# One B row of a Mamba scan made on the chip, three loads put in another order, and a weight scaling moved from ScalarE to VectorE

## The chip, the cores and the metric

The kernel runs on the 8 cores of one Trainium2 chip, one program on each, with no traffic between them. Two cores share one sequence of a batch of four: each computes the first stages for all 256 tokens of its sequence and the last ones for its own 128. The metric is the device time of the slowest core in microseconds (us).

The engines have short names in the profile: PE (TensorE matmul), PEld (its weight loads), DVE (VectorE), ACT (ScalarE), POOL (GpSimd), SP (SyncE, which issues all DMAs here). They run their own instruction streams and meet at semaphores.

## The reference, cut to what matters

Six residual blocks, each followed by a layer norm: a Mamba block, token-routed experts, a "thought" block (four small MLP steps on the last token, then a gated broadcast), an SSD block, cross attention and a mixture of experts. Three of them matter here.

```
# Mamba, d = 512 channels, S = 16 states, 256 tokens
x_dbl = silu(conv(x @ W_in)) @ W_x ; dt_in, B, C = split(x_dbl)
dt = softplus(dt_in @ W_dt + b_dt)
for n in 16:  h_n[t] = exp(dt[t]*A_n) * h_n[t-1] + dt[t]*u[t]*B[t, n]
y = sum_n h_n * C[:, n] + u*D ; out = (y * silu(z)) @ W_out

# thought: 4 times  t = layer_norm(thought); thought += gelu(t @ d1 + b1) @ d2 + b2

# SSD: 64 heads of 64, chunks of 32 tokens
normed = norm_w * (yg * rsqrt(mean(yg*yg) + eps)) ; out = normed @ out_proj.T
```

## The kernel before, in words

**Mamba (`stage_mamba`).** Channels lie on the partitions as 4 tiles of 128 (MC = 4) by 256 tokens. DVE's `tensor_tensor_scan` runs the recurrence for one state n over all 4 tiles (1,024 columns) at a time, n = 0 to 15. Each scan needs its decay `exp(dt*A_n)`, which ACT writes into PSUM (two banks, used in turn), and its drive `dt*u*B_n`. The B and C rows come out of a product with 32 partitions (`bc`), so one row must be spread over 128 partitions. SP stores `bc` to DRAM and loads B rows back with the partition broadcast, in pieces of 1, 3, 4, 4 and 4 rows (`PIECES`), then three C rows (`FAR`: 4, 7, 10) in three more loads. The other C rows are spread by PE, as a product of a broadcast identity column with `bc`. Drive 0 is made by DVE in two halves of two tiles, between the halves of dt and dt*u; drives 1 to 15 are made by POOL. POOL also multiplies the three far states with their C rows (`read_far_out`); DVE does it for the others (`read_out`).

**Filler work in Mamba.** The thought block's weights d1 and d2 are split into three bfloat16 parts ahead of time, in 4 pieces each. ACT casts a first part (`first_made`) after its decays of round n, POOL subtracts it (`take_first`) after drives 4, 5, 7 and 8, ACT casts a second part, POOL makes the third. ACT waits for d1 (`thought_up.wait`) in round 0 and for d2 (`thought_down.wait`) in round 4 (`SUMS_FROM`).

**SP's order in Mamba.** x, W_in in pieces, small tables, W_x, W_dt, the z half of W_in, `thought_small`, `thought_up` (1 MB); then it waits for `bc`, stores it, waits for the store, and issues the B pieces, the C rows, `thought_down` (1 MB), ids, positions, W_out, x by tokens, and the weights of later stages.

**Thought (`stage_thought`).** A serial chain between PE, DVE and ACT. DVE's first act is to wait for POOL's rotary tables (`rope.made`, 8 products), since its small tiles may lie where the tables' scratch lay; that the third parts of d2 are there follows from the same wait, as POOL makes them first.

**SSD (`stage_ssd`).** 16 steps of 256 features, in a software pipeline: in step i, PE projects x and z of step i, turns the hidden part of i-1, multiplies the chunks of i-1 and adds the output product of i-2. From step 6 on (`WHOLE_STEPS`) the projection weights are split into two parts: ACT makes the high parts (`make_w_hi`), POOL the low part for x and DVE that for z (`make_w_lo`). The output weights come in a ring of three; ACT multiplies each pair of 128x256 tiles with `norm_w` (L1878) before PE uses it. In every odd step up to 11 DVE makes the chunk sums (`segments`), which ACT takes the exponential of in the even step after.

Of the kernel before, what the change touches and what calls it, by code (L numbers as in the profile page):

```python
# [21 lines left out]
ALU = mybir.AluOpType  # L22
ACT = mybir.ActivationFunctionType
# [349 lines left out]
SM_COLS = dict(conv_w=MC * 3, conv_b=MC, b_dt=MC, a_log=MC * MS, d=MC)  # L373
PIECES = (0, 1, 4, 8, 12, 16)
FAR = (4, 7, 10)
# [3 lines left out]
def stage_mamba(nc, sh, io):  # L379


    with ExitStack() as ctx:
        def sb(name, shape, dt=F32):
# [26 lines left out]
        bc_mm, dt_in_mm, dt_in_ready, bc_ready, bc_stored = (s("m_" + n) for n in (  # L410
            "bc_mm", "dt_in_mm", "dt_in_ready", "bc_ready", "bc_stored"))
        dt_mm, dt_positive, abs_made, log_done, dt_ready, dtu_ready = (s("m_" + n) for n in (
            "dt_mm", "dt_positive", "abs_made", "log_done", "dt_ready", "dtu_ready"))
# [23 lines left out]
        def piece_at(q):  # L437

            i, j = divmod(q, PARTED)
            return (th.d1, th.d2)[i], slice(j * cut, (j + 1) * cut)  # L440
# [11 lines left out]

        DECAY, Y, BC, DT_IN, Z, C = 0, MC, MC, MC + 1, MC + 2, MC + 2
        HALVES = [slice(0, MC // 2), slice(MC // 2, MC)]
        half_bank = lambda bank, m: psum[:, bank + m // 2, m % 2 * TOK:(m % 2 + 1) * TOK]
        decay_bank = lambda n: DECAY + 2 * (n % 2)
        block = Programs()

        def drive_by(eng, n, part=slice(0, MC)):
            shape = [P, part.stop - part.start, TOK]  # L460
            return eng.tensor_tensor(drive[:, n % SLOTS, part, :], dtu[:, part, :], b_all[:, n, :].unsqueeze(1).broadcast_to(shape),  # L461
                                     ALU.mult)

        @block.sync
        def _(sp):
# [13 lines left out]
            sh.thought_small.load(sp, io)  # L479
            sh.thought_up.load(sp, io)  # L480
            sp.wait_ge(bc_ready, 1)
# [4 lines left out]
            for j, n in enumerate(FAR):  # L486
                sp.dma_start(c_far(j), bc_dram[MS + n, :].partition_broadcast(P)).then_inc(c_far_loaded, 16)
            sh.thought_down.load(sp, io)
            sh.ids.load(sp, io)
# [8 lines left out]
        def _(pool):  # L498
# [27 lines left out]
            for n in range(1, MS):  # L526
                pool.wait_ge(b_loaded[sum(n >= end for end in PIECES[1:])], 16)
                if n >= SLOTS:
                    pool.wait_ge(scan_done, n - SLOTS + 1)
                drive_by(pool, n).then_inc(drive_ready, 1)  # L530
                if n - 2 in FAR:
                    read_far_out(n - 2)
                elif n in TAKEN:
                    take_first(TAKEN.index(n))
# [16 lines left out]

        sh.split_late = split_late

        @block.tensor
        def _(pe):
# [27 lines left out]
            pe.wait_ge(wdt_loaded, 16)  # L583
            for m in range(MC):
                pe.matmul(psum[:, m, 0:TOK], w_dt[:, m * P:(m + 1) * P], dt_in[:, :], start=True, stop=True).then_inc(dt_mm, 1)
            pe.wait_ge(diag_made, MC)
            pe.wait_ge(bc_ready, 1)
            for m in range(MC):
# [47 lines left out]
        def _(act):  # L636
# [33 lines left out]

            for n in range(MS):
                if n >= 2:
                    act.wait_ge(scan_done, n - 1)
                for m in range(MC):
                    if n == 0 and m % (MC // 2) == 0:
                        act.wait_ge(dt_ready, m // (MC // 2) + 1)
                    a = act.activation(half_bank(decay_bank(n), m)[:, 1:TOK], dt[:, m, 1:TOK], ACT.Exp, scale=neg_a[:, m, n:n + 1])  # L677
                a.then_inc(decay_ready, 1)
                if n == 0:

                    for h, part in enumerate(HALVES):
                        act.wait_ge(gate_mm, h + 1)
                        act.activation(gate[:, part, :].rearrange("p m n -> p (m n)"), psum[:, Z + h, :], ACT.Copy).then_inc(z_kept, 1)
                if n == 0:
                    sh.thought_up.wait(act)
                if n == SUMS_FROM:
                    sh.thought_down.wait(act)
                if n < 2 * PARTED:
                    w, piece = piece_at(n)
                    act.activation(w.parts[0][:, piece], w.rest[:, piece], ACT.Copy).then_inc(first_made, 1)  # L690
                if SUMS_FROM <= n < SUMS_FROM + HO:
                    c = n - SUMS_FROM
                    act.activation(soft[:, c % MC, :], th.d2_w[:, c, :], ACT.Identity, accum_out=th.d2_mean[:, c:c + 1]).then_inc(sums_made, 1)
                if SECOND_FROM <= n < SECOND_FROM + PARTED:
                    make_second(n - SECOND_FROM)
# [13 lines left out]
        def _(v):  # L709
# [26 lines left out]
            v.wait_ge(dt_positive, MC)  # L736
            v.memset(psum[:, DECAY:DECAY + 4, 0:2 * TOK:TOK], 0.0).then_inc(resets_made, 1)
            for h, part in enumerate(HALVES):
# [4 lines left out]
                v.wait_ge(dtu_ready, h + 1)  # L743
                v.wait_ge(b_loaded[0], 16)
                link.mark(drive_by(v, 0, part))
            link.wait()
            flat = lambda tile, slot: tile[:, slot, :, :].rearrange("p m n -> p (m n)")

# [442 lines left out]
def stage_thought(nc, sh, io):  # L1191
# [9 lines left out]
    with sh.thought_ctx as ctx:  # L1201
# [4 lines left out]
        col, small = a.col, a.small  # L1206
        gate, mixed = sb("f_gate", [P, NT, DM]), sb("f_mixed", [P, NT, DM])
        thought = sb("f_thought", [P, KC])
        cen, sq, u, biased = (sb("f_" + n, [P, KC]) for n in ("cen", "sq", "u", "biased"))
# [29 lines left out]
        def _(pe):  # L1239
# [37 lines left out]
            for i in range(K_STEPS):  # L1277
# [7 lines left out]
                pe.wait_ge(dot_ready, i + 1)  # L1285
                sums(step_mean, dot[:, :]).then_inc(means_mm, 1)
                pe.wait_ge(hid_ready, i + 1)
                column_product(pe, triples(psum, DOWN, KC), a.d2, hid_parts, KC, HC).then_inc(down_mm, 1)
# [12 lines left out]
        def _(act):  # L1301
# [3 lines left out]
            for i in range(K_STEPS):  # L1305
# [6 lines left out]
                if i < K_STEPS - 1:  # L1312
                    sh.bring_in(act, ROOT)
            sh.bring_in(act, ACT.Sigmoid)
            act.wait_ge(gate_mm, NT)
            act.activation(gate[:, :, :].rearrange("p t n -> p (t n)"), psum[:, GATE, :], ACT.Sigmoid).then_inc(gate_ready, 1)
# [10 lines left out]
        def _(v):  # L1327
# [14 lines left out]

            v.wait_ge(sh.rope.made, 8)
            v.wait_ge(sh.kv_hi_made, 1)
# [167 lines left out]
def stage_ssd(nc, sh, io):  # L1512
# [16 lines left out]
    with sh.ssd_ctx as ctx:  # L1529
# [291 lines left out]
        def _(act):  # L1821
# [39 lines left out]
            def step(i, exists):  # L1861
# [4 lines left out]
                if exists(1):  # L1866
# [6 lines left out]
                    if is_split(i + 1):  # L1873
                        make_w_hi(i + 1, 0)
                    q = (i - 1) % RING_OUT
                    act.wait_ge(out_loaded[q], 16 * ((i - 1) // RING_OUT) + 16)
                    for f in range(2):
                        act.activation(w_out[:, q, f, :], w_out[:, q, f, :], ACT.Copy,  # L1878
                                       scale=k.norm_w[:, 2 * (i - 1) + f:2 * (i - 1) + f + 1]).then_inc(w_scaled, 1)
                if exists(2):  # L1880
# [121 lines left out]
        def _(v):  # L2002
# [46 lines left out]
            def step(i, exists):  # L2049
# [16 lines left out]
                if is_split(i + 1):  # L2066
                    make_w_lo(v, i + 1, 1)
                for r in at(i, 2 * STEPS - 1):
                    segments(r)
# [707 lines left out]
```

## Time and profile before

| what | us |
|---|---|
| median of 3 runs (406.54 to 407.35) | 406.99 |
| the profiled execution, its own time | 407.06 |
| its span on the slowest core (core 0), first to last instruction | 405.3 |
| spans of the eight cores | 399.1 to 405.3 |
| busy on core 0: PE / DVE / ACT / POOL | 352.7 / 265.7 / 267.9 / 177.9 |

The time outside the span is 407.06 - 405.3 = 1.8 us. Busy shares are means over stages that have different limits, so the stages are read one by one. In the rows, a line of a timeline is: start in us, length in us, engine, source line, operation, output<-inputs, shapes, count, and in brackets the engine's idle time before it and what ended it. L461 is line 461 of the kernel.

### The profile page before, as it was taken

The numbers are of one execution on the slowest core, as the hardware profiler recorded it, in microseconds if no ns is written. First come the engines' busy times: TensorE is split into PE (matmuls) and PEld (weight loads), VectorE is DVE, ScalarE is ACT, GpSimd is POOL, SyncE is SP. The second block draws the span as 40 slices with busy tenths as digits, with TensorE's granted clock in tenths as the row PEclk, the third lists the DMA queues.
The fourth block names the chain that finished last, engine by engine and source line by source line (L and its number), as shares of the span: only waits on it lengthen the run. The fifth ranks groups of instructions, "written<-read, shape, count | busy, mean of one in ns | idle before, by whom it ended". The sixth has DMA issues, their size and how long they took to land.

```text
span 405.3 us, 6748 instructions; the slowest of 8 cores (399.1 to 405.3 us)
## 1 busy us (share of the span) xinstructions
PE 352.7 (87%) x2292; PEld 272.6 (67%) x2292; DVE 265.7 (66%) x675; ACT 267.9 (66%) x575; POOL 177.9 (44%) x158
## 2 busy tenths in 40 slices
PE   7948878889799748889998999879999799999993
PEld 6623222388678537777897887769787589977772
DVE  1679989978555647995687867745367784424212
ACT  3766975455154547757989889797537689984222
POOL 0059999919600035876549567662205431000000
PEclk9977989999855659999999999999999999999998
DMA  6498800008920015672645745633009850000000
GB/s 164 144 213 276 282 4 1 0 2 235 322 91 2 2 59 155 128 159 60 133 102 180 150 78 134 113 88 88 2 1 290 228 125 2 0 2 0 2 1 13
DMA packets 32679, 40.84 MB, mean 101 GB/s; under 512 B 20364, under 2 KB 22700, under 8 KB 31533
## 3 DMA queue, kind: packets, MB, share of 16 engines
q1 hardware_dynamic: 32645, 40.41, 38.7%
q8 instruction: 18, 0.29, 0.3%
q14 instruction: 16, 0.13, 0.1%
HBM read 38.09 MB, written 0.21 MB: 95 GB/s over the span
## 4 chain that ended last, share of the span: by engine, by line
PE 37%; ACT 11%; DVE 6%; issue 4%; DMA 2%; SPq 2%; POOL 1%; DVEq 0%; ACTq 0%; POOLq 0%
PE psum L1675 5%; PE psum L2248 4%; PE psum L2558 4%; PE psum L1757 3%; ACT L237 3%; PE psum L188 3%; PE psum L190 2%; PE psum L189 2%; PE psum L2576 2%; PE psum L1745 2%; PE psum L2238 2%; DVE s_acc L2011 2%; PE psum L2201 2%; PE psum L2255 1%; PE psum L244 1%
## 5 line engine op out<-in xcount | busy, mean ns | idle before, releaser
L237 ACT ACT_TABLE_LOAD x38 | 48.8, 1283 | 1.5 <-PEq L2768 0.8
L2011 DVE SCALAR_TENSOR_TENSOR s_acc<-psum,s_conv,s_acc 128x255 f32<-128x255 f32 (+2 forms) x96 | 38.8, 474 | 15.9 <-ACT s_acc L1828 15.9
L461 POOL TENSOR_TENSOR m_drive<-m_dtu,m_b_all 128x1024 f32<-128x1024 f32 x15 | 35.5, 2383 | 23.6 <-DVE m_dtu L742 23.6
L758 DVE TENSOR_TENSOR_SCAN m_state<-psum,m_drive 128x1024 f32<-128x1024 f32 x16 | 36.4, 2283 | 2.5 <-POOL m_drive L461 1.9
L608 PE MATMUL psum<-m_read,ident 128*128 128x512 f32 x52 | 27.9, 666 | 8.5 <-DVE m_read L770 8.4
L677 ACT ACTIVATE psum<-m_dt,m_a 128x255 f32<-128x255 f32 x64 | 26.7, 462 | 11.7 <-DVE m_state L758 8.5
L1757 PE MATMUL psum<-s_ring_out,s_yg 128*128 128x256 f32 x128 | 32.1, 396 | 1.3 <-DVE s_yg L2056 1.3
L1757 PEld LDWEIGHTS psum<-s_ring_out,s_yg 128*128 128x128 f32 x128 | 24.5, 198 | 4.8 <-ACT s_ring_out L1878 1.2
L1967 POOL TENSOR_TENSOR s_sq_sum<-s_sq_sum,s_sq 128x512 f32<-128x512 f32 x15 | 19.2, 1278 | 16.4 <-ACT s_sq L1884 16.3
L608 PEld LDWEIGHTS psum<-m_read,ident 128*128 128x128 f32 x52 | 9.9, 208 | 22.6 <-DVE m_read L770 13.5
L1936 POOL TENSOR_TENSOR s_d_eye<-s_d,s_eye_c 128x512 f32<-128x512 f32 x4 | 5.5, 1385 | 40.4 <-POOLq L2682 40.4
L1675 PE MATMUL psum<-x_feat,s_ring_in 128*128 128x256 f32 x96 | 22.7, 382 | 0.0
L1828 ACT ACTIVATE s_acc<-psum,s_conv 128x256 f32<-128x256 f32 x32 | 16.3, 560 | 8.7 <-PE psum L190 5.3
L1591 POOL TENSOR_TENSOR s_w_x<-s_ring_in,s_w_x 128x512 fp32r<-128x512 f32 x10 | 12.8, 1280 | 20.4 <-ACT s_w_x L1859 20.4
L1745 PE MATMUL psum<-s_mat,s_hid 128*64 128x128 f32 x256 | 18.3, 281 | 2.8 <-DMA s_mat<-s_comp 1.8
L2011 DVE SCALAR_TENSOR_TENSOR s_bc<-psum,s_conv,s_bc 128x255 f32<-128x255 f32 (+2 forms) x48 | 19.4, 473 | 0.0
L1675 PEld LDWEIGHTS psum<-x_feat,s_ring_in 128*128 128x128 f32 x96 | 17.7, 190 | 2.5 <-issue 0.3
L1745 PEld LDWEIGHTS psum<-s_mat,s_hid 128*64 128x64 f32 x256 | 14.5, 136 | 6.9 <-issue 4.3
L2450 DVE TENSOR_REDUCE a_neg_max<-psum 128x1 f32<-128x512 f32 x16 | 11.0, 687 | 9.1 <-PE psum L190 9.1
L1675 PE MATMUL psum<-x_feat,s_w_bc 128*128 128x256 f32 x64 | 16.5, 403 | 0.0
L2558 PE MATMUL psum<-x_w_gu,own_feat 128*128 128x352 f32 x48 | 15.8, 460 | 0.0
L2541 POOL IOTA x_expert<- 128x8 int32 x1 | 0.1, 135 | 35.5 <-ACT own_feat L352 35.5
(385 smaller groups left out, 1044.3 us busy)
## 6 DMA issues: line engine op xcount, KB each, us to landing
s_ring_in<-in_s_w_in SPq DMA_DIRECT2D x32, 256.0 KB, 4.9
x_w_gu<-in_x_w_gu SPq DMA_DIRECT2D x1, 4224.0 KB
s_ring_out<-in_s_w_out SPq DMA_DIRECT2D x16, 256.0 KB, 5.2
x_w_dn<-in_x_w_dn SPq DMA_DIRECT2D x1, 2112.0 KB
f_d_w<-in_f_d_w SPq DMA_DIRECT2D x2, 1024.0 KB, 12.1
s_w_bc<-in_s_w_bc SPq DMA_DIRECT2D x1, 2048.0 KB, 10.4
a_w_q<-in_a_w_q SPq DMA_DIRECT2D x1, 2048.0 KB, 15.9
a_w_o<-in_a_w_o SPq DMA_DIRECT2D x1, 2048.0 KB, 21.9
```

The source lines that it names most:

```text
L237: act.add_instruction(mybir.InstLoadActFuncSet(name=self.nc.get_next_instruction_name(), act_func_set_id=TABLE_OF[function]))
L461: return eng.tensor_tensor(drive[:, n % SLOTS, part, :], dtu[:, part, :], b_all[:, n, :].unsqueeze(1).broadcast_to(shape), ALU.mult)
L608: mm = pe.matmul(psum[:, Y + h, :], sh.ident[:, :], src.rearrange("p m n -> p (m n)"), start=False, stop=n == MS - 1, skip_group_check=True)
L677: a = act.activation(half_bank(decay_bank(n), m)[:, 1:TOK], dt[:, m, 1:TOK], ACT.Exp, scale=neg_a[:, m, n:n + 1])
L758: v.tensor_tensor_scan(flat(state, n % SLOTS), decay, flat(drive, n % SLOTS), 0.0, ALU.mult, ALU.add).then_inc(scan_done, 1)
L1675: mm = pe.matmul(bank(b)[:, f, :], weights(f, c), x.feat[:, c, :], start=c == 0, stop=c == KC - 1)
L1745: mm = pe.matmul(bank(Y0 + i % 2)[h * SP:(h + 1) * SP, f, t * P:(t + 1) * P], hid[:, i % 2, t, f * P + h * SP:f * P + (h + 1) * SP], mat[: ...
L1757: mm = pe.matmul(bank(OUT)[:, t, :], yg[:, i % 2, f, t * P:(t + 1) * P], w_out[:, i % RING_OUT, f, :], start=i == 0 and t == 0 and f == 0, ...
L1828: act.activation(dst[:, f, :], bank(b)[:, f, :], ACT.Identity, bias=w[:, SK:SK + 1], scale=w[:, SK - 1:SK]).then_inc(done, 1)
L1967: pool.tensor_tensor(sq_sum[:, :, :], sq_sum[:, :, :], sq[:, i % 2], ALU.add).then_inc(sq_added, 1)
L2011: ins = v.scalar_tensor_tensor(out=dst[:, f, back:SEQ], in0=bank(b)[:, f, 0:SEQ - back], scalar=k.conv[:, row, SK - 1 - back:SK - back], i ...
L2558: mm = pe.matmul(psum[:, GU + e % RING, 0:2 * IM], x.feat[:, c, :], w_gu[:, e, c, :], start=c == 0, stop=c == KC - 1)
```

## The change

1. Mamba's B row 0 is no longer loaded. PE spreads it into PSUM (`first_b`, the free half of bank 2) between the second and third of its dt products, and DVE makes drive 0 from there. `PIECES` begins at row 1. As `first_b` lies where round 1's decays go, DVE clears that pair of banks after drive 0, and ACT's decays of round 1 wait for it (`first_driven`).
2. SP issues `thought_up` behind the B pieces and C rows instead of ahead of the wait for `bc`. ACT's wait for it moves from round 0 to round 2, and its 8 first parts from rounds 0 to 7 to rounds 2 to 9.
3. Thought: 128 columns (`f_apart`) keep the small tiles off the tables' scratch, DVE no longer waits for the tables (ACT does, ahead of the gate's sigmoid), and PE waits for the third parts ahead of its first d2 product.
4. SSD: the scaling of the output weights moves from ACT's step (behind its high part of x) to DVE's step (behind its low part of z, ahead of `segments`).

```diff
-PIECES = (0, 1, 4, 8, 12, 16)
+PIECES = (1, 4, 8, 12, 16)
...
+        first_b = psum[:, MC // 2, TOK:2 * TOK]
...
-        def drive_by(eng, n, part=slice(0, MC)):
+        def drive_by(eng, n, row, part=slice(0, MC)):
...
             sh.thought_small.load(sp, io)
-            sh.thought_up.load(sp, io)
             sp.wait_ge(bc_ready, 1)
...
                 sp.dma_start(c_far(j), bc_dram[MS + n, :].partition_broadcast(P)).then_inc(c_far_loaded, 16)
+            sh.thought_up.load(sp, io)
             sh.thought_down.load(sp, io)
...
             for m in range(MC):
+                if m == MC // 2:
+                    pe.wait_ge(const_made, 3)
+                    pe.wait_ge(bc_ready, 1)
+                    pe.matmul(first_b, sh.ident[0:2 * MS, 0:1].broadcast_to([2 * MS, P]), bc[:, :], start=True, stop=True).then_inc(b_mm, 1)
                 pe.matmul(psum[:, m, 0:TOK], w_dt[:, m * P:(m + 1) * P], dt_in[:, :], start=True, stop=True).then_inc(dt_mm, 1)
             pe.wait_ge(diag_made, MC)
-            pe.wait_ge(bc_ready, 1)
...
             for n in range(MS):
+                if n == 1:
+                    act.wait_ge(first_driven, 1)
...
-                if n == 0:
+                if n == 2:
                     sh.thought_up.wait(act)
...
-                if n < 2 * PARTED:
-                    w, piece = piece_at(n)
+                if 2 <= n < 2 + 2 * PARTED:
+                    w, piece = piece_at(n - 2)
...
-            v.memset(psum[:, DECAY:DECAY + 4, 0:2 * TOK:TOK], 0.0).then_inc(resets_made, 1)
+            v.memset(psum[:, DECAY:DECAY + 2, 0:2 * TOK:TOK], 0.0).then_inc(resets_made, 1)
...
-                v.wait_ge(b_loaded[0], 16)
-                link.mark(drive_by(v, 0, part))
+                v.wait_ge(b_mm, 1)
+                link.mark(drive_by(v, 0, first_b, part))
             link.wait()
+            v.memset(psum[:, decay_bank(1):decay_bank(1) + 2, 0:2 * TOK:TOK], 0.0).then_inc(first_driven, 1)
+            v.wait_ge(first_driven, 1)
...
+        sb("f_apart", [P, 128])
...
+                if i == 0:
+                    sh.wait_thirds(pe)
                 pe.wait_ge(hid_ready, i + 1)
...
+            act.wait_ge(sh.rope.made, 8)
             act.wait_ge(gate_mm, NT)
...
-            v.wait_ge(sh.rope.made, 8)
             v.wait_ge(sh.kv_hi_made, 1)
...
-                    q = (i - 1) % RING_OUT
-                    act.wait_ge(out_loaded[q], 16 * ((i - 1) // RING_OUT) + 16)
-                    for f in range(2):
-                        act.activation(w_out[:, q, f, :], w_out[:, q, f, :], ACT.Copy,
-                                       scale=k.norm_w[:, 2 * (i - 1) + f:2 * (i - 1) + f + 1]).then_inc(w_scaled, 1)
...
                     make_w_lo(v, i + 1, 1)
+                if exists(1):
+                    q = (i - 1) % RING_OUT
+                    v.wait_ge(out_loaded[q], 16 * ((i - 1) // RING_OUT) + 16)
+                    for f in range(2):
+                        v.tensor_scalar(w_out[:, q, f, :], w_out[:, q, f, :], k.norm_w[:, 2 * (i - 1) + f:2 * (i - 1) + f + 1], None,
+                                        ALU.mult).then_inc(w_scaled, 1)
                 for r in at(i, 2 * STEPS - 1):
                     segments(r)
```

## Rows read from the trace of the kernel before

**Rows 1.** The cores' view: span and mean granted TensorE clock of two cores.
```profile
core 0: 405.3 us, clock 0.915
...
core 3: 399.3 us, clock 0.926
```

**Rows 2.** The timeline of DVE on core 0, 18 to 60 us.
```profile
23.20 0.69 DVE L461 TENSOR_TENSOR m_drive<-m_dtu,m_b_all 128x512 f32<-128x512 f32 x1 [2.11 <-DMA m_b_all<-m_bc_dram]
...
25.98 2.29 DVE L758 TENSOR_TENSOR_SCAN m_state<-psum,m_drive 128x1024 f32<-128x1024 f32 x1
...
35.13 2.28 DVE L758 TENSOR_TENSOR_SCAN m_state<-psum,m_drive 128x1024 f32<-128x1024 f32 x1
...
58.11 2.29 DVE L758 TENSOR_TENSOR_SCAN m_state<-psum,m_drive 128x1024 f32<-128x1024 f32 x1 [1.21 <-POOL m_drive L461]
```

**Rows 3.** The same timeline on core 3.
```profile
21.11 0.69 DVE L461 TENSOR_TENSOR m_drive<-m_dtu,m_b_all 128x512 f32<-128x512 f32 x1
...
23.89 2.29 DVE L758 TENSOR_TENSOR_SCAN m_state<-psum,m_drive 128x1024 f32<-128x1024 f32 x1
```

**Rows 4.** POOL's timeline on core 0, 20 to 110 us.
```profile
25.30 9.77 POOL L461 TENSOR_TENSOR m_drive<-m_dtu,m_b_all 128x1024 f32<-128x1024 f32 x4 [23.62 <-DVE m_dtu L742]
35.03 1.16 POOL L512 TENSOR_TENSOR f_d_w<-f_d_w,f_d_part 128x512 f32<-128x512 f32 x1
...
41.89 2.35 POOL L522 TENSOR_TENSOR m_acc<-m_state,m_w_in 128x1024 f32<-128x1024 f32 x1
...
76.29 4.49 POOL L512 TENSOR_TENSOR f_d_w<-f_d_w,f_d_part 128x512 f32<-128x512 f32 x4
```

**Rows 5.** Busy time by stretch, core 0; the fifth number with a count is POOL's.
```profile
50.00:80.50 30.50, 24.04 (x51) 9.28 (x52) 28.30 (x18) 18.41 (x43) 30.50 (x18) 0.94 0.01 3
```

**Rows 6.** ACT's timeline on core 0, 20 to 110 us.
```profile
38.16 0.63 ACT L690 ACTIVATE f_d_part<-f_d_w 128x512 bf16<-128x512 f32 x1 [2.35 <-DMA f_d_w<-in_f_d_w]
...
39.09 1.65 ACT L677 ACTIVATE psum<-m_dt,m_a 128x255 f32<-128x255 f32 x4
```

**Rows 7.** Busy time by stretch, core 0; last columns: granted clock, DMA share, GB/s.
```profile
17.00:21.00 4.00, 4.00 (x20) 3.53 (x19) 2.71 (x7) 3.81 (x9) 0.00 (x0) 1.00 0.25 62
21.00:27.00 6.00, 2.60 (x11) 1.88 (x10) 3.78 (x6) 2.82 (x7) 1.70 (x1) 0.90 1.04 284
27.00:31.00 4.00, 1.03 (x3) 0.31 (x1) 3.77 (x3) 4.00 (x10) 4.00 (x3) 0.50 0.95 96
31.00:35.00 4.00, 3.04 (x4) 1.18 (x4) 4.00 (x3) 3.11 (x9) 4.00 (x2) 0.50 0.97 306
```

**Rows 8.** The timeline of all engines on core 0, 104 to 109 us.
```profile
105.87 0.58 PE L1056 MATMUL psum<-x_feat,ones 128*128 128x1 f32 x4 [0.57 <-ACT x_feat L352]
...
107.71 0.16 DVE L1330 SCALAR_TENSOR_TENSOR f_cen<-psum,x_feat 128x2 f32<-128x2 f32 x1 [1.49 <-POOL r_k_cos L878]
```

**Rows 9.** ACT's timeline in two SSD steps (7 and 8), core 0.
```profile
220.94 0.91 ACT L1878 ACTIVATE s_ring_out<-s_ring_out,s_norm_w 128x256 f32<-128x256 f32 x2
...
222.26 0.62 ACT L1889 ACTIVATE s_acc<-s_acc 128x512 f32<-128x512 f32 x1
...
229.62 0.63 ACT L1889 ACTIVATE s_acc<-s_acc 128x512 f32<-128x512 f32 x1 [0.26 <-DVE s_acc L2011]
```

**Rows 10.** DVE's timeline in the same two steps, core 0.
```profile
219.56 2.43 DVE L2011 SCALAR_TENSOR_TENSOR s_acc<-psum,s_conv,s_acc 128x255 f32<-128x255 f32 x6 [2.74 <-ACT s_acc L1828]
...
223.92 0.69 DVE L1591 TENSOR_TENSOR s_w_z<-s_ring_in,s_w_z 128x512 fp32r<-128x512 f32 x1 [1.10 <-ACT s_w_z L1859]
...
231.84 1.43 DVE L1591 TENSOR_TENSOR s_w_z<-s_ring_in,s_w_z 128x512 fp32r<-128x512 f32 x1
```

**Rows 11.** POOL's timeline in the same two steps, core 0.
```profile
228.12 1.28 POOL L1591 TENSOR_TENSOR s_w_x<-s_ring_in,s_w_x 128x512 fp32r<-128x512 f32 x1 [4.38 <-ACT s_w_x L1859]
```

**Rows 12.** DVE's timeline on core 0, 0 to 100 us: two tensor-by-scalar lines.
```profile
78.48 2.45 DVE L943 TENSOR_SCALAR e_mask<-token_ids 128x256 f32<-128x256 int32 x1
80.85 0.69 DVE L945 TENSOR_SCALAR e_at_least<-token_ids 128x256 f32<-128x256 int32 x3
```

More of the change, by code:

```diff
@@ L411, in stage_mamba @@
             "bc_mm", "dt_in_mm", "dt_in_ready", "bc_ready", "bc_stored"))
+        b_mm, first_driven = s("m_b_mm"), s("m_first_driven")
         dt_mm, dt_positive, abs_made, log_done, dt_ready, dtu_ready = (s("m_" + n) for n in (
@@ L457, in stage_mamba @@
         block = Programs()
-        def drive_by(eng, n, part=slice(0, MC)):
+        def drive_by(eng, n, row, part=slice(0, MC)):
             shape = [P, part.stop - part.start, TOK]
-            return eng.tensor_tensor(drive[:, n % SLOTS, part, :], dtu[:, part, :], b_all[:, n, :].unsqueeze(1).broadcast_to(shape),
-                                     ALU.mult)
+            return eng.tensor_tensor(drive[:, n % SLOTS, part, :], dtu[:, part, :], row.unsqueeze(1).broadcast_to(shape), ALU.mult)
         @block.sync
@@ L529, in _ @@
                     pool.wait_ge(scan_done, n - SLOTS + 1)
-                drive_by(pool, n).then_inc(drive_ready, 1)
+                drive_by(pool, n, b_all[:, n, :]).then_inc(drive_ready, 1)
                 if n - 2 in FAR:
@@ L550, in split_late @@
             pool.wait_ge(ctx_lo_made, 1)
-        sh.split_late = split_late
+        sh.split_late, sh.wait_thirds = split_late, lambda eng: eng.wait_ge(third_made, 2 * PARTED)
         @block.tensor
```

## The prediction

> **What bounds the kernel now.** I read the cores' view first: the spans run from 399.3 to 405.3 us, core 0 is the slowest, and the clock differs little [rows 1]. Core 0's execution took 407.06 us, so 1.8 us lie outside its span. No engine is full over the whole span, so the three stages that the diff touches are read by their timelines, each for the wait that ends last in it.
>
> *Mamba's start.* DVE's timeline shows it: drive 0 waits 2.11 us for B row 0, and scan 0 begins at 25.98 [rows 2]. Core 3 shows the same stage without that wait: its row came sooner, its drive 0 began at 21.11 and its scan 0 at 23.89 [rows 3], both 2.1 us ahead of core 0. So the wait is on the path.
>
> *Mamba's middle.* From its first drive at 25.30 POOL has no gap: drives, the first takes and far reads run on end [rows 4], and in the stretch 50 to 80.5 it is busy for all 30.50 us [rows 5]. Scans wait for its drives, 1.21 us before the one at 58.11 [rows 2]. So POOL sets this stage's end, and what delays POOL once delays Mamba. ACT is delayed too, by 2.35 us until the load of d2 has landed, at 38.16 [rows 6], but that is round 4, and POOL still had first parts of d1 to take.
>
> *The transfers.* By stretch, the loads move 62 GB/s at 17 to 21 us, 284 at 21 to 27, 96 at 27 to 31 and 306 at 31 to 35 [rows 7]. The slow third stretch moved 96 x 4.00 = 384 KB, which is the three C rows of 128 KB in their place in the queue, so one such row costs 4.00 / 3 = 1.33 us.
>
> *Thought.* DVE's first product of the serial chain waits 1.49 us for POOL's tables, until 107.71, while PE's sums were done at 105.87 + 0.58 = 106.45 [rows 8].
>
> *SSD.* ACT and DVE wait for each other: the silu of `s_acc` at 222.26 follows a convolution that DVE ends at 219.56 + 2.43 = 221.99, and that at 229.62 waits for DVE outright [rows 9, 10].
>
> **The change, part by part.**
>
> *Row 0 by PE.* Removed: DVE's wait of 2.11 us. Added: one matmul between dt products, of which PE does 20 in the 4 us there [rows 7] and whose successors are not asked for yet, and a clearing of eight columns, under 0.1 us by its size. Both cost nothing in the sum; uncovered, they would cost under 1 us. The gain is capped at 2.1 us by core 3.
>
> *The load of d1 moved.* It goes from before the store of `bc` to behind the 15 remaining B rows and three C rows. That is just where d2 stood, with one row fewer ahead of it. d2 landed at 38.16. One row at the C rows' price makes it 38.16 - 1.33 = 36.8; if the row had been free, 38.2. At the other end the whole slow first stretch goes with it: its 62 x 4.00 = 248 KB at 284 GB/s need 0.87 us instead of 4.00, so 38.16 - 3.13 = 35.0. I take 36.5, near the row's price and a little toward the lower end, since row 0 was that stretch's main transfer. Call this landing T.
>
> What waits for T: ACT stands in round 2 ahead of piece 0, with the decays of round 3 behind it. Piece 0 takes 0.63 (0.5 to the next instruction), the four decays 1.65 [rows 6], so scan 3 begins at T + 2.2 instead of 35.13 [rows 2]: with T = 36.5, 3.6 us later. The scans find 1.21 us again in front of the scan at 58.11, so DVE alone would end some 2.4 later at most. POOL: in place of its take at 35.03 it takes piece 0 at T + 0.6, and from that take to the far read at 41.89 it has 6.86 us of work [rows 4]; that makes T + 7.5. The far read also needs scan 4, which ends at T + 2.2 + 3.3 + 2.3 = T + 7.8 (3.3 from scan to scan, 2.3 its length). So the far read comes at about T + 7.9 and Mamba's shift is T + 7.9 - 41.9 = T - 34.0, but not less than -2.1. At T = 36.5 it is **+2.5 us**: the gain at the start is spent, and more, on a wait in round 2. Bounds +1.0 and +4.2. The 2.35 us wait for d2 in round 4 goes or shrinks at no gain, as ACT is late already; d2 lands some 3.5 us behind d1 (1 MB at 306 GB/s), and is asked for two rounds on. Everything behind it in the queue moves by some 3 us, and its first users stand behind Mamba's end.
>
> *Thought.* The chain could start at 106.5 instead of 107.71: **-1.2 us**, bounds 0 (another wait, such as the mean's) and -1.5. What ACT then waits for, the tables, is long done at the gate.
>
> *SSD.* ACT loses 0.91 us per step, 0.79 as the spacing to the next instruction [rows 9]; but its silu cannot come before DVE's convolution, so 222.26 - 221.99 = 0.27 is all that the even step gives, and the odd step, where it waits for DVE already, gives nothing. DVE gains two scalings. The nearest row is three tensor-by-scalar products in 0.69 us, one 0.28 with 0.2 spacing, so a pair takes 0.41 [rows 12]; the dearest of the size, 2.45 us, ran beside POOL. Where DVE is ahead, a pair is hidden by its idle time, 2.74 us before 219.56 [rows 10]. In the odd steps with segments it is not: from 223.92 the low part, the pair, segments, products and the convolution that the silu at 229.62 waits for run on end. There a pair of steps changes by +0.41 - 0.27 = +0.14, four times, in steps 5, 7, 9 and 11, which have both the low part and segments: **+0.6 us**. Bounds: -3.2 if each of four scalings on ACT counts in full (4 x 0.79), +1.9 if ACT's 0.27 is lost and the pair takes 0.48.
>
> Would POOL slow the scalings? `make_w_lo` took 1.43 instead of 0.69 at 231.84 [rows 10], with POOL at work; but in the odd step, where it matters, POOL is idle for 4.38 us up to 228.12 [rows 11], which covers 223.92 + 0.7 to + 1.2. A rule speaks against the change here: by the Trainium skill, SBUF — State Buffer, "Who interferes with whom", tensor-by-scalar operations that engage a two-port mode and GpSimd's instructions exclude each other for a whole instruction. The row of 2.45 us beside 0.28 agrees with that [rows 12]; by the rule the pairs would be delayed only where POOL runs, so here the sum would stay.
>
> *Sum.* +2.5 - 1.2 + 0.6 = +1.9; 407.06 + 1.9 = 408.96. The profiled execution stands 0.07 above the median of 406.99, so I forecast **408.9 us**.
>
> **The rivals.**
>
> A, *the queue drains faster* (faster): the C rows too move at 284 GB/s, as they need no longer follow a slow start. 384 KB then take 1.35 instead of 4.00, so T = 35.0 - 2.65 = 32.4, Mamba -1.6, sum -1.6 - 1.2 + 0.6 = -2.2, 404.8 us. It decides from T below 33.8. For it: core 3's row landed 2 us sooner in the same code [rows 3]. Against: 96 GB/s stands in the middle of the queue, not at its start [rows 7].
>
> B, *ACT is SSD's bound* (faster): -3.2 in place of +0.6, sum -1.9, 405.1 us. For: the scaling sits on ACT's unbroken run before the silu. Against: 0.27 and the wait at 229.62 [rows 9].
>
> C, *near cancelling*: T about 34.0, halfway between the lower bound and A (from 33.8 to 35.4 the sum stays within 0.8 us), Mamba 0, sum -0.6, 406.4 us. Mamba's change does nothing there that shows.
>
> D, *scalings locked by POOL* (slower): each pair in four odd steps waits like the row at 231.84, 0.74 longer, +3.0 on the sum: 411.9 us. It decides if POOL's work slips into DVE's run after 223.92. Against: 4.38 us idle [rows 11].
>
> **How the numbers follow.** A measurement of this kernel can tell 0.2%, 0.8 us. Forecast 0.48, A 0.13, B 0.13, C 0.20, D 0.06. Faster are A and B, 0.26; same is C, 0.20; slower the forecast and D, 0.54. The forecast's own range, from T = 35.4 to 38.2, is 407.8 to 410.6. The range for 8 in 10 takes in A and B and leaves out most of D and the far ends of the SSD bounds: 404.6 to 411.2.
>
> **What would show it.** Start: scan 0 near 24 on core 0 and no wait for row 0. Load: ACT's first `L690`-like piece after a DMA wait of several us in round 2, at T; T is the number on which the sign hangs, and 34.6 is where the sum turns (34.6 - 34.0 - 1.2 + 0.6 = 0). POOL: a gap before its first take, and the far read of state 4 at T + 7.9. Thought: the gap of 1.49 gone, the next product at 106.5 plus the shift. SSD: the period of two steps longer by 0.1; the pair at 0.41 without a neighbour on POOL. The prediction is wrong if T lies below 33.8, if the silu of even steps comes 0.8 earlier, or if DVE's pair takes over 1 us in odd steps.

## The result and the profile after

The changed kernel takes 411.8 us at the median of the three executions that count (411.56 to 412.08) against 407.1 before: a ratio of 1.012, 95% interval 1.010 to 1.014. It is slower by 4.7 us; forecast was slower, by 1.9 us, with 411.2 us as the upper end. Executions in which one die ran at a lower clock throughout are left out here and below, so some kernels have few timed runs.

The time is that of the slowest core, and it scatters by some us. The mean of the eight spans is steadier, and carries the comparisons below: 402.1 us before (49 executions in three sets, whose means lie within 0.1 us), 406.8 after (seven executions, two sets). It still scatters by 0.8 us from one execution of the kernel before to the next, so a mean of two executions is known to some 0.6 us and one of five to some 0.4.

The cores' view of the profiled execution (own time 411.77 us):

```profile
core 0: 408.9 us, clock 0.908
...
core 4: 410.0 us, clock 0.909
...
core 7: 402.8 us, clock 0.928
```

Core 4 is the slowest now. DVE's timeline there answers to [rows 2]:

```profile
24.21 0.69 DVE L463 TENSOR_TENSOR m_drive<-m_dtu,psum 128x512 f32<-128x512 f32 x1
...
27.12 4.47 DVE L766 TENSOR_TENSOR_SCAN m_state<-psum,m_drive 128x1024 f32<-128x1024 f32 x2
...
32.62 2.28 DVE L766 TENSOR_TENSOR_SCAN m_state<-psum,m_drive 128x1024 f32<-128x1024 f32 x1
...
43.65 2.29 DVE L766 TENSOR_TENSOR_SCAN m_state<-psum,m_drive 128x1024 f32<-128x1024 f32 x1 [7.64 <-ACT psum L683]
```

Drive 0 follows dt*u without a wait; but scan 3, at 35.13 in [rows 2], stands at 43.65 behind 7.64 us of idle time. ACT's timeline on the same core says why, and answers to [rows 6]:

```profile
29.44 1.67 ACT L683 ACTIVATE psum<-m_dt,m_a 128x255 f32<-128x255 f32 x4 [0.48 <-DVE m_state L766]
41.43 0.63 ACT L696 ACTIVATE f_d_part<-f_d_w 128x512 bf16<-128x512 f32 x1 [10.32 <-DMA f_d_w<-in_f_d_w]
41.97 1.65 ACT L683 ACTIVATE psum<-m_dt,m_a 128x255 f32<-128x255 f32 x4
```

The 10.32 us are the wait for d1 in round 2, with the decays of round 3 behind it. POOL's timeline, against [rows 4]:

```profile
26.31 9.26 POOL L463 TENSOR_TENSOR m_drive<-m_dtu,m_b_all 128x1024 f32<-128x1024 f32 x4 [24.63 <-DVE m_dtu L748]
42.14 1.15 POOL L513 TENSOR_TENSOR f_d_w<-f_d_w,f_d_part 128x512 f32<-128x512 f32 x1 [6.57 <-ACT f_d_part L696]
...
49.33 2.35 POOL L523 TENSOR_TENSOR m_acc<-m_state,m_w_in 128x1024 f32<-128x1024 f32 x1 [0.31 <-DVE m_state L766]
```

POOL, without a gap before, now has one of 6.57 us, and the far read of state 4 begins at 49.33 = 41.43 + 7.90. Core 7, the fastest, shows the same distance, first in ACT's timeline and then in POOL's:

```profile
34.13 0.63 ACT L696 ACTIVATE f_d_part<-f_d_w 128x512 bf16<-128x512 f32 x1 [7.06 <-DMA f_d_w<-in_f_d_w]
```

```profile
42.03 2.36 POOL L523 TENSOR_TENSOR m_acc<-m_state,m_w_in 128x1024 f32<-128x1024 f32 x1 [0.30 <-DVE m_state L766]
```

All eight cores give 7.9 us, with T from 34.1 to 41.4 and a mean of 36.8. In the thought stage (all engines, core 4, against [rows 8]) the wait for the tables is gone:

```profile
113.33 0.58 PE L1064 MATMUL psum<-x_feat,ones 128*128 128x1 f32 x4 [0.56 <-ACT x_feat L352]
...
114.01 0.16 DVE L1342 SCALAR_TENSOR_TENSOR f_cen<-psum,x_feat 128x2 f32<-128x2 f32 x1 [0.33 <-PE psum L1064]
```

In SSD, DVE's timeline on core 4 (against [rows 10]) shows the pair of scalings in step 1 first, then in step 7 and in step 8:

```profile
179.16 1.79 DVE L2078 TENSOR_SCALAR s_ring_out<-s_ring_out,s_norm_w 128x256 f32<-128x256 f32 x2
...
229.58 0.61 DVE L2078 TENSOR_SCALAR s_ring_out<-s_ring_out,s_norm_w 128x256 f32<-128x256 f32 x2
...
232.72 2.42 DVE L2017 SCALAR_TENSOR_TENSOR s_acc<-psum,s_conv,s_acc 128x255 f32<-128x255 f32 x6
...
238.40 0.61 DVE L2078 TENSOR_SCALAR s_ring_out<-s_ring_out,s_norm_w 128x256 f32<-128x256 f32 x2
```

A pair without a neighbour on POOL holds DVE for 0.52 us (229.58 to 230.10, where the segments start); in step 1 it took 1.79, in step 3 1.49. The pair of step 3, and then POOL's timeline on the same core in steps 1 and 3:

```profile
195.82 1.49 DVE L2078 TENSOR_SCALAR s_ring_out<-s_ring_out,s_norm_w 128x256 f32<-128x256 f32 x2
```

```profile
179.70 2.15 POOL L1942 TENSOR_TENSOR s_d_eye<-s_d,s_eye_c 128x512 f32<-128x512 f32 x2
...
195.64 1.27 POOL L1973 TENSOR_TENSOR s_sq_sum<-s_sq_sum,s_sq 128x512 f32<-128x512 f32 x1
```

POOL had work during both pairs. ACT's silu waits for the convolution in both kinds of step now (ACT's timeline, core 4, against [rows 9]):

```profile
227.30 0.63 ACT L1895 ACTIVATE s_acc<-s_acc 128x512 f32<-128x512 f32 x1 [0.45 <-DVE s_acc L2017]
...
235.17 0.63 ACT L1895 ACTIVATE s_acc<-s_acc 128x512 f32<-128x512 f32 x1 [1.33 <-DVE s_acc L2017]
```

By stretch, in us, as means over the eight cores of one profiled execution of each kernel (marks: the start of `e_x_own` on DVE, of `f_cen`, and of the 16 silus of `s_acc` on ACT):

| stretch | before | after | difference |
|---|---|---|---|
| start to `e_x_own` (Mamba) | 89.9 | 92.9 | +3.0 |
| to `f_cen` (experts, into thought) | 17.61 | 16.46 | -1.15 |
| to the first silu | 59.2 | 59.1 | -0.1 |
| first to fifth silu | 29.1 | 29.6 | +0.5 |
| fifth to thirteenth | 65.4 | 66.3 | +0.9 |
| thirteenth to the end | 141.4 | 142.2 | +0.8 |

The differences add up to 4.0 us, the difference of the mean spans of these two executions (402.65 and 406.6 us); over all executions it is 4.7.

### The profile page after: what moved, and what is told of

Its sections match the earlier page's. It is cut to its first block, busy times and chain, and to the rows that moved or that the text cites. A ratio compares the mean times of both kernels' runs of the same rounds, so it can differ in the third digit from the quotient of the medians.

```text
span 410.0 us, 6754 instructions; the slowest of 8 cores (402.8 to 410.0 us)
## 1 busy us (share of the span) xinstructions
PE 356.4 (87%) x2294; PEld 272.0 (66%) x2294; DVE 275.2 (67%) x708; ACT 255.7 (62%) x543; POOL 176.2 (43%) x158
## 4 chain that ended last, share of the span: by engine, by line
PE 29%; DVE 14%; ACT 10%; issue 5%; SPq 2%; DMA 1%; POOL 1%; DVEq 0%; ACTq 0%; POOLq 0%
DVE s_acc L2017 5%; PE psum L2570 3%; ACT L237 3%; PE psum L2260 3%; PE psum L1768 2%; PE psum L1686 2%; PE psum L2588 2%; PE psum L188 2%; PE psum L189 2%; PE psum L190 2%; PE psum L2213 2%; ACT s_gate L1899 1%; PE psum L2250 1%; PE psum L2267 1%; DVE s_yg L2062 1%
## 5 line engine op out<-in xcount | busy, mean ns | idle before, releaser
L612 PE MATMUL psum<-m_read,ident 128*128 128x512 f32 x52 | 32.3, 757 | 13.7 <-DVE m_read L778 13.6
L612 PEld LDWEIGHTS psum<-m_read,ident 128*128 128x128 f32 x52 | 11.0, 230 | 28.4 <-DVE m_read L778 17.5
L1942 POOL TENSOR_TENSOR s_d_eye<-s_d,s_eye_c 128x512 f32<-128x512 f32 x4 | 4.2, 1069 | 38.6 <-POOLq L2694 38.6
L1895 ACT ACTIVATE s_acc<-s_acc 128x512 f32<-128x512 f32 x16 | 10.1, 630 | 15.3 <-DVE s_acc L2017 15.3
L1686 PEld LDWEIGHTS psum<-x_feat,s_ring_in 128*128 128x128 f32 x96 | 17.7, 190 | 2.5 <-issue 0.3
L1686 PE MATMUL psum<-x_feat,s_w_bc 128*128 128x256 f32 x64 | 16.4, 402 | 0.0
## 6 DMA issues: line engine op xcount, KB each, us to landing
a_w_q<-in_a_w_q SPq DMA_DIRECT2D x1, 2048.0 KB, 16.2
```

Of the source, the lines that this page charges most:

```text
L612: mm = pe.matmul(psum[:, Y + h, :], sh.ident[:, :], src.rearrange("p m n -> p (m n)"), start=False, stop=n == MS - 1, skip_group_check=True)
L1686: mm = pe.matmul(bank(b)[:, f, :], weights(f, c), x.feat[:, c, :], start=c == 0, stop=c == KC - 1)
```

## The experiments

**Each part undone or alone.** The load put back:

```diff
             sh.thought_small.load(sp, io)
+            sh.thought_up.load(sp, io)
             sp.wait_ge(bc_ready, 1)
...
-            sh.thought_up.load(sp, io)
             sh.thought_down.load(sp, io)
```

> The load of d1 is issued ahead of the wait for bc again; everything else is as after the change. Theory L (the late load makes the loss): on all eight cores of the changed kernel the far read of state 4 began 7.9 us after that load's end (34.1 to 41.4 us), so with the load early Mamba ends about 2.1 us earlier than before the change and 5 to 7 us earlier than after it, and the time is 407.1 - 2.1 - 1.2 + 1.6 = 405.4 us. Theory S (the scalings on VectorE make most of the loss): the time stays above 409.

Measured: ratio to before 0.9991 (0.9950 to 1.0032); mean span 402.1 us, 4.7 below the changed kernel. Mamba's end is 87.8 us, 5.1 below the changed kernel's mean and 2.1 below before. Theory L holds for the load; its time, 405.4, was missed by about 1 us (406.5, mean over five executions).

The scaling put back on ScalarE, with the load late:

```diff
+                    for f in range(2):
+                        act.activation(w_out[:, q, f, :], w_out[:, q, f, :], ACT.Copy,
+                                       scale=k.norm_w[:, 2 * (i - 1) + f:2 * (i - 1) + f + 1]).then_inc(w_scaled, 1)
...
-                    for f in range(2):
-                        v.tensor_scalar(w_out[:, q, f, :], w_out[:, q, f, :], k.norm_w[:, 2 * (i - 1) + f:2 * (i - 1) + f + 1], None,
-                                        ALU.mult).then_inc(w_scaled, 1)
```

> The scaling of SSD's output weights is back on ScalarE; the load stays late. Theory L: the stretch of SSD from the first to the thirteenth silu goes from 104.7 back to about 103.2 us, so 411.9 - 1.6 = 410.3 us. Theory S: back to 407 or below.

Measured: ratio 1.0032 (0.9998 to 1.0066), a mean of 408.5 us; mean span 404.7, 2.1 below the changed kernel, which is more than the 1.6 expected. The stretch from the fifth to the thirteenth silu takes 65.5 us, as before the change. Mamba ends at 93.1 us, so the load's loss stands untouched by this.

Both put back, which leaves row 0 and the thought stage:

> Load early and scaling on ScalarE: what is left of the change is B row 0 by TensorE and the waits of the thought stage. Theory L: 407.1 - 2.1 - 1.2 = 403.8 us. Rival R (the slowest core is made slow by something else at the start, such as a lower granted clock, and the 2.1 us of row 0 do not show in the slowest core): 405.5 to 406.

Measured: no time that counts; on four cores of its profiled execution, at granted clocks of 0.92 to 0.93, Mamba ended at 87.7 us and `f_cen` followed 16.46 later, the gains at the places that theory L names. A second run of the same kernel:

> Row 0 by TensorE and the thought stage's waits alone (load of d1 early, scaling on ScalarE), once more, since its first runs were nearly all disturbed. Theory L: 2.1 us from Mamba's start and 1.15 us from the thought stage on every core, so 407.1 - 3.3 = 403.8 us. Rival G (part is given back, by falls of the granted clock that put about 1.4 us on a core at a time): 405 to 406 us.

Measured: 404.0 and 404.7 us, mean span 400.0 us, 2.1 below before. That is too few executions for an interval. Mamba and thought gain 1.7 + 1.15 = 2.8 us in its profile (Mamba's end 88.2); some 0.7 does not arrive in the mean span, which is about the uncertainty of two executions. The measured time lies between L and G, nearer L.

The scaling alone, on the kernel before:

```diff
                 if is_split(i + 1):
                     make_w_lo(v, i + 1, 1)
+                if exists(1):
+                    q = (i - 1) % RING_OUT
+                    v.wait_ge(out_loaded[q], 16 * ((i - 1) // RING_OUT) + 16)
+                    for f in range(2):
+                        v.tensor_scalar(w_out[:, q, f, :], w_out[:, q, f, :], k.norm_w[:, 2 * (i - 1) + f:2 * (i - 1) + f + 1], None,
+                                        ALU.mult).then_inc(w_scaled, 1)
```

> The kernel before, with only the scaling moved to VectorE. If the pair costs what the trace after shows (silu to silu 104.7 instead of a median of 103.2 us): 407.1 + 1.5 = 408.6 us. If it costs what I forecast (+0.14 in four pairs of steps): 407.7 us. Theory S: above 410.

Measured: ratio 1.0025 (1.0007 to 1.0044), 408.1 us as the mean of 11 executions; mean span 403.9, +1.8. From the first to the fifth silu it takes 29.6 us, from the fifth to the thirteenth 66.3, just as in the changed kernel: by the stretches and the mean span the price is the trace's, not the one forecast. The time alone cannot tell them apart, as its interval of +0.3 to +1.8 us takes in both.

The four combinations fit together. Mean spans, in us:

| | scaling on ACT | scaling on DVE |
|---|---|---|
| load early | 400.0 | 402.1 |
| load late | 404.7 | 406.8 |

The late load costs 4.7 us in either column, the scaling 2.1 in either row; from the 402.1 before, row 0 and the thought stage give 2.1. That both agree to the tenth is luck: the 400.0 rests on two executions.

**The place in the queue as a dose.** The load between the B pieces and the C rows:

```diff
+            sh.thought_up.load(sp, io)
             for j, n in enumerate(FAR):
                 sp.dma_start(c_far(j), bc_dram[MS + n, :].partition_broadcast(P)).then_inc(c_far_loaded, 16)
-            sh.thought_up.load(sp, io)
```

> After the change, but the load of d1 is issued between the B pieces and the three C rows. Theory L (the load's end T sets Mamba, far read of state 4 at T + 7.9): the three C rows took 4.0 us in the trace of before, so T comes 4 us earlier, 31 to 36 us over the cores in place of 34.1 to 41.4, and Mamba's end (the start of e_x_own) falls from a mean of 92.9 to about 88.9 us; the time goes from 411.9 to 408 us. Rival W (it is not the place in the queue; the cores' transfers are slow in this stretch whatever stands ahead): T and the time stay where they are, 411 to 412.

Measured: ratio 1.0012 (0.9987 to 1.0038), mean span 402.8; T from 30.9 to 34.4 us, Mamba's end 89.0 against 88.9 expected. ACT's and POOL's timelines on core 4 (here T = 32.42, the far read at 40.33, 7.91 later):

```profile
32.42 0.63 ACT L696 ACTIVATE f_d_part<-f_d_w 128x512 bf16<-128x512 f32 x1 [4.65 <-DMA f_d_w<-in_f_d_w]
```

```profile
40.33 2.36 POOL L523 TENSOR_TENSOR m_acc<-m_state,m_w_in 128x1024 f32<-128x1024 f32 x1 [0.31 <-DVE m_state L766]
```

Busy time by stretch on that core (last column: GB/s) shows the slow stretch behind d1 now:

```profile
24.00:29.00 5.00, 0.82 (x4) 0.29 (x2) 5.00 (x3) 3.29 (x9) 5.00 (x3) 0.90 0.90 270
29.00:32.00 3.00, 2.58 (x3) 1.17 (x4) 3.00 (x3) 0.00 (x0) 3.00 (x2) 0.50 1.04 124
```

Rival W is out: the 384 KB of single rows ahead of the load are worth 3.6 to 4.0 us (T is 32.8 as a mean, 36.8 and 36.4 in the two profiled executions of the changed kernel), and Mamba's end follows T one to one. Why single rows move so slowly is not shown.

**The wait covered, the load left late.**

```diff
-                if n == 2:
+                if n == 6:
                     sh.thought_up.wait(act)
-                if 2 <= n < 2 + 2 * PARTED:
+                if 6 <= n < 6 + 2 * PARTED:
...
-        SUMS_FROM, SECOND_FROM = 4, 8
-        TAKEN = (4, 5, 7, 8)
+        SUMS_FROM, SECOND_FROM = 8, 12
+        TAKEN = (8, 10, 11, 13)
```

> After the change, with the load of d1 in its late place, but ScalarE waits for it in round 6 in place of 2 (d2: round 8), and GpSimd takes its first four pieces after drives 8, 10, 11 and 13 in place of 4, 5, 7 and 8. Theory L (what costs is the wait in round 2, not the place of the load): the stall is covered up to T of some 42 us, Mamba's end falls from a mean of 92.9 to 88 us, and the time from 411.9 to 406.5 us. Rival P (GpSimd has no slack, so pieces taken later end later): the gap ahead of its first take stays idle, its work ends 4 to 5 us later, and Mamba's end stays at 91 to 93 us.

Measured: 406.9 and 408.2 us, mean span 403.7. No core waits for d1 any more, and the far read comes at 37.9 to 39.3 us. Of the late load's 4.7 us, 3.1 come back. But Mamba ends at 90.2 us, between L and P. DVE's and PE's timelines on core 3, and PE's in the kernel with the load put back (last fence), show where 3.3 us went on that core (Mamba's end is 90.8 us there, and 87.5 with the load put back):

```profile
76.62 3.32 DVE L951 TENSOR_SCALAR e_mask<-token_ids 128x256 f32<-128x256 int32 x1
```

```profile
81.28 5.38 PE L622 MATMUL psum<-m_w_out,m_gate 128*128 128x256 f32 x16 [2.16 <-DVE m_gate L790]
```

```profile
79.71 3.69 PE L622 MATMUL psum<-m_w_out,m_gate 128*128 128x256 f32 x16 [1.16 <-DVE m_gate L790]
```

POOL's last pieces end at 79.8 us, 1.6 later than with the load put back; DVE's mask operation is held until then (3.32 us, 2.45 in [rows 12]); so the gate comes later, PE stands idle for 2.16 in place of 1.16 us, and its output product runs slower. Busy time by stretch on core 3 gives the clock behind that, 0.50, the lower of its two levels (1.2 GHz):

```profile
83.00:86.00 3.00, 3.00 (x8) 2.33 (x7) 0.55 (x2) 0.55 (x1) 0.00 (x0) 0.50 0.00 0
```

**The scaling elsewhere.** On DVE in even steps alone (on row 0, the thought stage and the early load):

```diff
+                    if i % 2:
+                        q = (i - 1) % RING_OUT
+                        act.wait_ge(out_loaded[q], 16 * ((i - 1) // RING_OUT) + 16)
...
+                if exists(1) and i % 2 == 0:
+                    q = (i - 1) % RING_OUT
+                    v.wait_ge(out_loaded[q], 16 * ((i - 1) // RING_OUT) + 16)
```

> Row 0 by TensorE and the thought stage as after the change, the load of d1 early, and the scaling of the output weights on VectorE in even steps alone, on ScalarE in odd ones. If DVE's pair costs only where DVE is on the chain (odd steps) and ACT's relief of 0.24 us is real in even steps, the stretch from the fifth to the thirteenth silu is 65.4 - 4 x 0.24 = 64.4 us (before 65.4, after 66.3), and the time is 1 us below that of the same kernel with the scaling on ScalarE, about 403 us. Rival: the scaling on DVE costs wherever it stands, 65.8 us or more.

Measured: ratio 0.9891 (0.9848 to 0.9934), the fastest kernel of the study at 403.6 us. But the stretch from the fifth to the thirteenth silu takes 65.45 us: neither gain nor loss. My expectation, like the prediction, paired the wrong steps: the silu at 222.26 that follows ACT's scaling [rows 9] is step 7's, an odd one, as is DVE's pair on the chain; in step 6 the two about cancel, and in the even steps behind it both are hidden. Step 4 is another matter. ACT's timeline on core 3, the fourth and fifth silu here, and then in the same kernel with the scaling on ACT:

```profile
185.18 0.62 ACT L1902 ACTIVATE s_acc<-s_acc 128x512 f32<-128x512 f32 x1
...
191.66 0.63 ACT L1902 ACTIVATE s_acc<-s_acc 128x512 f32<-128x512 f32 x1
```

```profile
186.50 0.62 ACT L1900 ACTIVATE s_acc<-s_acc 128x512 f32<-128x512 f32 x1
...
193.53 0.62 ACT L1900 ACTIVATE s_acc<-s_acc 128x512 f32<-128x512 f32 x1
```

The distance is 6.48 us in place of 7.02, and so on every core: there ACT's relief counts. Most of the kernel's gain is still that of row 0 and the thought stage. Its mean span, 398.9 us, is 1.1 below that of the kernel with the scaling on ACT (400.0), but three and two executions do not settle how much of that is the scaling's.

On DVE from step 5 on, in odd steps ahead of the low part of z:

```diff
+                if exists(1) and i >= 5 and i % 2:
+                    scale_out(i)
                 if is_split(i + 1):
                     make_w_lo(v, i + 1, 1)
+                if exists(1) and i >= 5 and i % 2 == 0:
+                    scale_out(i)
```

> Row 0 by TensorE and the thought stage as after the change, the load of d1 early; the scaling on ScalarE up to step 4, from step 5 on VectorE, in odd steps ahead of the low part of z (where VectorE stood idle for 1.10 us) and in even steps behind it. ScalarE's relief and VectorE's pair belong to the same odd step, which is why the alternating kernel gave nothing. If the pair fits the gap: the stretch from the fifth to the thirteenth silu falls from 65.4 to 65.4 - 4 x 0.24 = 64.4 us. If GpSimd's low part of x, which runs in that gap, holds the pair up (pair 1.4 us or more in place of 0.5): 65.4 to 66.5 us, no gain.

Measured: ratio 0.9954 (0.9922 to 0.9985), mean span 400.6; the stretch from the fifth to the thirteenth silu takes 65.7 us, which is the second case of the expectation. DVE's timeline on core 3, then POOL's:

```profile
218.35 1.30 DVE L2051 TENSOR_SCALAR s_ring_out<-s_ring_out,s_norm_w 128x256 f32<-128x256 f32 x2
```

```profile
217.94 1.29 POOL L1980 TENSOR_TENSOR s_sq_sum<-s_sq_sum,s_sq 128x512 f32<-128x512 f32 x1
```

POOL's operation ends at 219.23, and the pair, 0.5 elsewhere, takes 1.30. The gap was idle on DVE but not on POOL.

**The changed kernel once more.**

> The changed kernel once more, for a second look at T, the end of the load of d1, on its eight cores. If the 41.4 us of its slowest core came from the low clock at its start (its store of bc was 3 us late), then in a look where no core falls in clock before the store, the latest T is about 38.5 us, the slowest core's Mamba ends at about 94.7 us (T + 56.1), and the mean of the cores' Mamba ends is again 92 to 93.5 us. If the spread is the load's own, the latest T is again above 40 us with every store at 15 to 16.5 us. In both cases the far read of state 4 stands at T + 7.9 on every core.

Measured: ratio 1.0131 (1.0085 to 1.0176), mean span 406.7, Mamba's end 92.6 us as a mean. A core fell in clock again (core 1, its store of `bc` at 18.89), so neither condition was met, and that core is again the slowest: T = 38.89, the far read at 46.79, Mamba's end 95.0. Its load ended 20.0 us behind the store, core 4's in the first profiled execution 22.4. The other stores stand at 15 to 17 us, so of core 4's 41.4 us about 3 go with the late store and about 2 with the load itself.

## Why the prediction was right in its way and wrong in its size

- **Row 0.** Right. Drive 0 has no wait, and with the load early Mamba ends 1.7 to 2.1 us sooner (88.2 and 87.8 against 89.9 us).
- **The load.** The mechanism was right to 0.1 us: far read at T + 7.9 on all 24 cores profiled with the load last, and on eight more with it ahead of the C rows. T was sized rightly too: 36.5 forecast, means of 36.8 and 36.4 in the two profiled executions. Mamba's shift was +3.0 for +2.5. The bound of 38.2 for T was too low for single cores: a core whose start runs at the lower clock stores `bc` up to 3 us late and hands that on, and in both executions such a core was the slowest.
- **Thought.** Right: -1.15 for -1.2.
- **SSD.** This is the step that failed: "+0.6 us", with +1.9 as its bound. It measured +1.8 alone and +2.1 beside the other parts in the mean span, and +1.4 in the stretches of the traces. From the fifth to the thirteenth silu the four pairs of steps lengthen by 0.9 us, 0.23 each as a mean where I had 0.14: the pair takes 0.52 for 0.41, and ACT gives back 0.23 for 0.27 (three pairs of steps lengthen by 0.3, the first hardly). I counted only steps 5 to 11 and looked for POOL only there; in steps 1 and 3, which have segments but no low part, POOL was at work and the pairs took 1.79 and 1.49. That is rival D's mechanism, in steps that I had not counted, and my own sign of being wrong, a pair of over 1 us in an odd step. The pair of step 1 makes the third silu late (8.4 us behind the second, 7.1 before), but not the fourth: from the second to the fourth it takes 16.2 us, 16.4 before. The pair of step 3 does count: from the fourth to the fifth it takes 7.8 us, 7.0 before. Together that leaves the +0.5 ahead of the fifth silu.
- **What is left over.** By the mean spans the change costs 2.8 us more than forecast (4.7 for 1.9). Of these, 1.5 belong to the scaling (2.1 for 0.6); 1.3 stand without it, in the kernel with the scaling on ACT (404.7 against 402.1, +2.6, where Mamba and thought were to make +1.3). Mamba explains 0.5 of them. So a second term failed: the rest of the kernel, which the prediction put at nothing without a reason. The terms as measured in the traces, +3.0 - 1.15 + 1.4, make +3.2 of +4.7. Some 0.7 is only the distance of the profiled executions from the mean of all. The other 0.8 lie behind the thirteenth silu: the changed kernel takes 142.2 and 142.7 us there in its two profiled executions, before 141.4. The last pairs of scalings fall there, too, but cost nothing of their own, as the best cores take 20.9 us to the sixteenth silu in both kernels; the code behind that silu is the same but for the last pair. In this part single cores lose 1.4 or 1.65 us at a time (20.9 or 22.3 us from the thirteenth to the sixteenth silu, 118.9 or 120.55 us from there on), and more of them do so in the changed kernel. Busy time by stretch shows a lower granted clock there; on core 0 of the changed kernel:

```profile
270.00:280.00 10.00, 7.64 (x53) 6.89 (x52) 4.87 (x12) 7.12 (x13) 6.27 (x5) 0.83 0.33 63
290.00:300.00 10.00, 9.27 (x56) 7.85 (x57) 3.64 (x20) 3.03 (x4) 1.26 (x1) 0.83 0.01 2
```

and on core 2 of the kernel before, a core without the loss:

```profile
270.00:280.00 10.00, 8.62 (x79) 7.66 (x75) 6.28 (x14) 7.91 (x16) 5.72 (x5) 1.00 0.46 108
...
290.00:300.00 10.00, 9.14 (x69) 8.70 (x70) 6.71 (x34) 3.01 (x15) 0.00 (x0) 1.00 0.01 2
```

Why more cores fall there in the changed kernel stays open; no run took that apart. The traces give a lead, not a cause. In the four profiled executions with the load late and the scaling on DVE throughout, the loss of 1.4 us stands on 21 of 32 cores and that of 1.65 or more on 30; in the four with the load early and the scaling wholly or partly on ACT, on 6 and 17 of 32. The mixed kernels lie between (5 and 6 of 8 with the load late, 7 and 11 of 16 with the scaling on DVE).

- **The rivals.** A and C would have needed T below 35.4 as a mean. B is refuted: the ACT relief is 0.23 us per pair of steps from the fifth silu on (9.07 to 8.84 us from the seventh to the eighth). D's place and price were off, its sign and mechanism were not. That its 411.9 us is the measured time is luck: it put 3.6 us on SSD, which cost 2.1, and the rest came from the late load and from parts that the change did not aim at.
- **The rule on port sharing** (the Trainium skill, SBUF — State Buffer, "Who interferes with whom") is borne out by the pairs: 0.52 us alone, 1.30 to 1.79 beside POOL. I had applied it to the four steps that I counted, and it held there: POOL was idle beside those pairs, and each took 0.61 us from its first start to its last end.

## What to carry to other kernels

Moving a load behind others moves everything that waits for it by the price of what it now stands behind, and single rows spread over all partitions can cost far more in a queue than their bytes (here 384 KB took some 4 us, 96 GB/s, where the stretch behind moved 306 [rows 7]); so leave the load where it is, or move the wait past the new landing, which gave back 3.1 of 4.7 us here. Before moving an operation to an engine, list every step in which that engine is on the chain, not only the regular ones, and what GpSimd does in it. A change in several parts is judged part by part: here 2.1 us gained and 6.8 lost came in one diff.

## What the runs showed of the hardware

TensorE's clock can fall at the very start. PE's timeline on core 4 of the changed kernel:

```profile
5.41 1.10 PE L559 MATMUL psum<-x_feat,m_w_in 128*128 128x256 f32 x4 [0.88 <-DMA m_w_in<-in_m_w_in]
8.10 5.49 PE L559 MATMUL psum<-x_feat,m_w_in 128*128 128x256 f32 x12 [1.59 <-DMA m_w_in<-in_m_w_in]
```

Busy time by stretch there, and on core 7, which waited less:

```profile
8.00:14.00 6.00, 5.90 (x14) 4.52 (x14) 2.22 (x5) 2.11 (x5) 0.00 (x0) 0.50 0.66 182
```

```profile
8.00:14.00 6.00, 6.00 (x23) 3.22 (x24) 3.74 (x12) 4.84 (x10) 0.00 (x0) 1.00 0.44 117
```

Behind two idle spells of 0.88 and 1.59 us the granted clock is 0.50 (1.2 GHz), and four products take 5.49 / 3 = 1.83 us in place of 1.10. On 8 of the 96 cores profiled the granted clock is below 1 between 8 and 14 us and the store of `bc` comes at 17.7 us or later (17.0 at most on the others), once also with the start of the kernel before (the run with only the scaling moved), so it is no doing of the change; but it puts up to 3 us on the core that sets the time.
